# Two operands of VectorE's products moved from SBUF to PSUM in the convolutions of a graph network

## The chip, the cores and the metric

The kernel runs on one core of a Trainium2 chip. The metric is the device time of one execution in microseconds, as the median of three runs.

## The reference

A graph of 12,500 nodes with 32 features and 400,000 directed edges, sorted by target node. Two layers follow each other.

The first is a pair of Gaussian-mixture convolutions with a shortcut. For each edge and each of K Gaussians a weight is formed from three edge features, and the source node's projected features are summed at the target:

```
xg  = (x @ g).reshape(n, k, cout);  xj = xg[src]
d   = edge_attr[:, None, :] - mu[None, :, :]
w   = exp(-0.5 * sum(d * d / (EPS + sigma[None] ** 2), axis=-1))
agg = segment_sum(einsum('eko,ek->eo', xj, w), dst) / max(count, 1)
out = agg + x @ root + bias
```

Convolution 1 (five Gaussians) and the shortcut (one Gaussian) both start from x, convolution 2 (five) from the result of convolution 1; batch norms, ELU and a layer norm stand between. The second layer is a message-passing network: for each edge an MLP over both end nodes and 16 edge features, in both directions, summed at the nodes, then a node MLP and a layer norm.

## The kernel before, in words

The sum over edges is taken ahead of the projection: for each node the weighted sums of the raw source rows are built, 32 columns per Gaussian, and the projection is done once per node afterwards. `gmm_sums` (line 769) does this, called twice from `build`: "conv1" with six Gaussians (five of convolution 1, one of the shortcut) and a column that counts edges, 193 columns in all, and "conv2" with five, 160 columns. Both calls have the same loop.

The edges are taken in chunks of 512, as 128 partitions by T = 4. Some 784 chunks are needed, since each chunk belongs to one window of 128 nodes that starts at a half block. Four sets of buffers (BUFS = 4, index u) are used in turn, and each engine runs its own loop over the chunks; semaphores alone tie them:

- **SyncE** (line 801) loads source indices, target indices and three edge features of a chunk, when the product of the chunk four before has been made and its targets have been used.
- **GpSimd** (line 815) waits for the three loads and issues four indirect DMAs (line 819), each of which gathers 128 rows of 32 values from the node table in HBM to `rows`. Its indices, `srci`, lie in SBUF.
- **ScalarE** (line 887) makes `lo` (line 891), the target's number within the window, and the exponential `wgt` of the summed exponents (line 900). In conv1 it also does, once in four chunks, a count over 3125 columns that belongs to a later stage (line 897).
- **VectorE** (line 854) works one chunk in an order written out by hand: the difference to the means (858); the two additions of the window's sums into the table Z (842 and 844) for the chunk two before; the square (863); the product of the chunk before (850, `multiply`), that is each gathered row times each Gaussian's weight, 128 x 4 x K x 32, to `wx`; the scaling (867); the one-hot comparison (874) of a column table, shifted by a register, with `lo`, to `hot`, 128 x 512; and the sum over three features (877).
- **TensorE** (line 905) waits for `wx` and multiplies `hot` with `wx`, four matmuls in fp32 (eight passes in the trace) that accumulate in a PSUM tile `agg`, one of four (line 910).

The column table `col2` (0 to 127, twice) is made once at the start. `wgt` (line 789) and `col2` lie in SBUF, as do `rows`, `lo`, `dif`, `sq`, `sc`, the means `mu` and the factors `nis`. Each block begins with a clear of Z on VectorE (line 828), during which GpSimd can already gather the first four chunks.

The flow stage (9.7 to 17.4 ms) has comparable instructions, which the change does not touch: gathers and scatters by indirect DMA on lines 1292 and 1281, a one-hot comparison of the same two kinds of operands as line 874 (line 1346: column table and `lo`, both in SBUF), and a product of ranks that lie in PSUM with a one-hot matrix in SBUF (line 1350).

Of the kernel before, what the change touches and what calls it, by code (L numbers as in the profile page):

```python
# [18 lines left out]
FP32 = mybir.dt.float32  # L19
# [3 lines left out]
ALU = mybir.AluOpType  # L23
ACT = mybir.ActivationFunctionType
AX = mybir.AxisListType

P = 128
N = 12500
E = 400000
C = 32  # L30
# [8 lines left out]
T = 4  # L39
# [4 lines left out]
BUFS = 4  # L44
# [31 lines left out]
def before(i, u, bufs=2):  # L76

    return (i, u - 1) if u else (i - 1, bufs - 1)


def earlier(i, u, n, bufs=NBUFS):

    return (i, u - n) if u >= n else (i - 1, u - n + bufs)


def turns(engine, n, step, last=None, bufs=2):


    n, final = n if isinstance(n, tuple) else (n, n - 1)
    for u in range(bufs):  # L90
        step(0, u)
    with engine.Fori(1, n) as i:
        for u in range(bufs):
            step(i, u)
    if last is not None:
        last(final, bufs - 1)


def started(i):

    return not (isinstance(i, int) and i == 0)
# [112 lines left out]
def chained(engine, done):  # L214

    count = [0]

    def link(instruction):
        count[0] += 1
        instruction.then_inc(done, 1)  # L220
        engine.wait_ge(done, count[0])
    return link
# [537 lines left out]
def turns_of(engine, loops, k, bufs=BUFS):  # L760

    least, most = (n * (BUFS // bufs) for n in (MIN_TURNS[k], MAX_TURNS[k]))
    at = 4 * k + (0 if bufs == BUFS else 2)
    n = engine.snap(engine.value_load(loops[0:1, at:at + 1], min_val=least, max_val=most))
    final = engine.snap(engine.value_load(loops[0:1, at + 1:at + 2], min_val=least - 1, max_val=most - 1))
    return n, final


def gmm_sums(nc, go, tag, edge_rows, table, K, with_count, mu, nis, k0, Z, col2, row_off, row_lower, row_upper, row_shift,
# [4 lines left out]
    with ExitStack() as own:  # L774
        def each(name, shape, dt=FP32):
            return [own.enter_context(nc.sbuf_tensor(f"{tag}_{name}{u}", shape, dt)) for u in range(BUFS)]
# [4 lines left out]
        def sem2(name):  # L781
            return sem.each(name, BUFS)
# [3 lines left out]
        lo = each("lo", [P, T])  # L786
        hot = each("hot", [P, T, P])
        dif, sq, sc = each("dif", [P, T, K, D3]), each("sq", [P, T, K, D3]), each("sc", [P, T, K, D3])
        logw, wgt = each("logw", [P, T, K]), each("wgt", [P, T, K])
        wx = each("wx", [P, T, W])  # L790
        agg = [own.enter_context(nc.psum_tensor(f"{tag}_agg{u}", [P, 512], FP32)) for u in range(BUFS)]
        loaded, gathered = sem2("loaded"), sem2("gathered")
        logw_ready, w_ready, wx_ready = sem2("logw_ready"), sem2("w_ready"), sem2("wx_ready")
        agg_done, added, cleared = sem2("agg_done"), sem2("added"), sem("cleared")
# [4 lines left out]
        @block.sync  # L799
        def _(sp):  # L800
            def load(i, u):
                off = sp.value_load(row_off[0:1, bass.ds(BUFS * i + u, 1)], min_val=0, max_val=E)
                if started(i):
                    sp.wait_ge(wx_ready[u], i)
                    sp.wait_ge(lo_ready[u], i)
                    plain(sp, go)
                sp.dma_start(srci[u][:, :], s_src[bass.ds(off, CH)].rearrange("(p t) -> p t", t=T)).then_inc(loaded[u], 16)
                sp.dma_start(dsti[u][:, :], s_dst[bass.ds(off, CH)].rearrange("(p t) -> p t", t=T)).then_inc(loaded[u], 16)
                sp.dma_start(ea[u][:, :, :].rearrange("p t d -> p (t d)"),
                             s_ea3[bass.ds(off, CH), :].rearrange("(p t) d -> p (t d)", t=T)).then_inc(loaded[u], 16)  # L810
            turns(sp, turns_of(sp, loops, 0), load, bufs=BUFS)
# [13 lines left out]
        @block.vector  # L825
        def _(dve):
            link0 = chained(dve, cleared)
            link0(nc.vector.memset(Z[:, :], 0.0))
            if with_count:
                for u in range(BUFS):  # L830
                    link0(nc.vector.memset(wx[u][:, :, K * C:W], 1.0))

            def add(i, u):

                at = bass.ds(BUFS * i + u, 1)
                lower = dve.value_load(row_lower[0:1, at], min_val=0, max_val=NB)
                upper = dve.value_load(row_upper[0:1, at], min_val=0, max_val=NB)
                dve.wait_ge(agg_done[u], i + 1)
                if started(i) or u:
                    dve.wait_ge(added[u - 1], 2 * before(i, u, BUFS)[0] + 2)  # L840
                z = Z[0:HW, bass.ds(lower * ZW, W)]
                nc.vector.tensor_tensor(z, z, agg[u][0:HW, 0:W], ALU.add).then_inc(added[u], 1)  # L842
                z = Z[HW:P, bass.ds(upper * ZW, W)]
                nc.vector.tensor_tensor(z, z, agg[u][HW:P, 0:W], ALU.add).then_inc(added[u], 1)

            def multiply(i, u):

                dve.wait_ge(gathered[u], (i + 1) * 16 * T)
                dve.wait_ge(w_ready[u], i + 1)
                nc.vector.tensor_tensor(wx[u][:, :, 0:K * C].rearrange("p t (k c) -> p t k c", c=C),  # L850
                                        rows[u][:, :, :].unsqueeze(2).to_broadcast([P, T, K, C]),
                                        wgt[u][:, :, :].unsqueeze(3).to_broadcast([P, T, K, C]), ALU.mult).then_inc(wx_ready[u], 1)

            def weigh(i, u):


                dve.wait_ge(loaded[u], (i + 1) * 48)
                nc.vector.tensor_tensor(dif[u][:, :, :, :], ea[u][:, :, :].unsqueeze(2).to_broadcast([P, T, K, D3]),
                                        mu[:, k0:k0 + K, :].unsqueeze(1).to_broadcast([P, T, K, D3]), ALU.subtract).then_inc(dif_ready[u], 1)
                if started(i) or u >= 2:  # L860
                    add(*earlier(i, u, 2, BUFS))
                dve.wait_ge(dif_ready[u], i + 1)
                nc.vector.tensor_tensor(sq[u][:, :, :, :], dif[u][:, :, :, :], dif[u][:, :, :, :], ALU.mult).then_inc(sq_ready[u], 1)
                if started(i) or u:
                    multiply(*before(i, u, BUFS))
                dve.wait_ge(sq_ready[u], i + 1)
                nc.vector.tensor_tensor(sc[u][:, :, :, :], sq[u][:, :, :, :],
                                        nis[:, k0:k0 + K, :].unsqueeze(1).to_broadcast([P, T, K, D3]), ALU.mult).then_inc(sc_ready[u], 1)

                shift = dve.value_load(row_shift[0:1, bass.ds(BUFS * i + u, 1)], min_val=0, max_val=HW)  # L870
                dve.wait_ge(lo_ready[u], i + 1)
                if started(i):
                    dve.wait_ge(agg_done[u], i)
                nc.vector.tensor_tensor(hot[u][:, :, :], col2[:, bass.ds(shift, P)].unsqueeze(1).to_broadcast([P, T, P]),  # L874
                                        lo[u][:, :].unsqueeze(2).to_broadcast([P, T, P]), ALU.is_equal)
                dve.wait_ge(sc_ready[u], i + 1)
                nc.vector.tensor_reduce(logw[u][:, :, :], sc[u][:, :, :, :], AX.X, ALU.add).then_inc(logw_ready[u], 1)  # L877

            def finish(i, u):
                multiply(i, u)  # L880
                add(i, u - 1)
                add(i, u)
            turns(dve, turns_of(dve, loops, 0), weigh, finish, bufs=BUFS)

        @block.scalar
        def _(act):
            def exponent(i, u):
                act.wait_ge(loaded[u], (i + 1) * 48)
                if started(i):
                    act.wait_ge(logw_ready[u], i)  # L890
                nc.scalar.activation(lo[u][:, :], dsti[u][:, :], ACT.Identity, bias=less_first[:, bass.ds(BUFS * i + u, 1)]).then_inc(lo_ready[u], 1)
                if tally is not None and u == 0:

                    src_f, junk, thr, diff = tally
                    if started(i):
                        act.wait_ge(tallied, i)
                    nc.scalar.activation(junk, src_f, ACT.Sign, bias=thr[:, bass.ds(i, 1)], scale=-1.0,
                                         accum_out=diff[:, bass.ds(i, 1)]).then_inc(tallied, 1)
                act.wait_ge(logw_ready[u], i + 1)
                nc.scalar.activation(wgt[u][:, :, :], logw[u][:, :, :], ACT.Exp).then_inc(w_ready[u], 1)  # L900
            turns(act, turns_of(act, loops, 0), exponent, bufs=BUFS)

        @block.tensor
# [714 lines left out]
```

## Time and profile before

| | |
|---|---|
| median of three runs | 18507.26 us (18504.51 to 18507.61) |
| span of the profiled execution | 18513.2 us |
| GpSimd busy | 13053.8 us, 71% |
| TensorE busy | 10811.1 us, 58% |
| VectorE busy | 8614.0 us, 47% |
| ScalarE busy | 3283.4 us, 18% |
| block conv1 | 190 to 4545 us |
| block conv2 | 4715 to 9055 us |
| flow stage | 9700 to 17400 us |

The span runs from the first to the last instruction of one profiled execution; it stands 5.9 us above the median of the runs. Busy shares are of the span. A gather on GpSimd counts as busy while its DMA is being issued, not while the data travel.

### The profile page before, as it was taken

The numbers are of one execution on the slowest core, as the hardware profiler recorded it, in microseconds if no ns is written. First come the engines' busy times: TensorE is split into PE (matmuls) and PEld (weight loads), VectorE is DVE, ScalarE is ACT, GpSimd is POOL, SyncE is SP. The second block draws the span as 40 slices with busy tenths as digits, with TensorE's granted clock in tenths as the row PEclk, the third lists the DMA queues.
The fourth block names the chain that finished last, engine by engine and source line by source line (L and its number), as shares of the span: only waits on it lengthen the run. The fifth ranks groups of instructions, "written<-read, shape, count | busy, mean of one in ns | idle before, by whom it ended". The sixth has DMA issues, their size and how long they took to land. (4 is left out here: it accounts for less than half of the span.)

```text
span 18513.2 us, 272019 instructions
## 1 busy us (share of the span) xinstructions
PE 10811.1 (58%) x47182; PEld 8105.9 (44%) x47182; DVE 8614.0 (47%) x25189; ACT 3283.4 (18%) x10005; POOL 13053.8 (71%) x12750
## 2 busy tenths in 40 slices
PE   3554444445344444444466666666666666666698
PEld 2443333334333333333444444444444444444496
DVE  4555555555544444444533333333333333333385
ACT  1222222222000000000112222222222222222111
POOL 4777777776677777777457777777777777777600
PEclk7555555556555555555577878878878788777897
DMA  2111111112111111111021111111111111111253
GB/s 42 15 14 13 13 13 14 13 14 66 15 14 14 14 14 14 14 14 14 8 46 42 42 42 42 42 42 42 42 42 42 42 42 42 42 42 42 49 155 91
DMA packets 1841858, 629.25 MB, mean 34 GB/s; under 512 B 1581058, under 2 KB 1684546, under 8 KB 1840904
## 3 DMA queue, kind: packets, MB, share of 16 engines
q0 software_dynamic: 401408, 414.69, 10.1%
q1 hardware_dynamic: 1437326, 214.02, 7.4%
q10 hardware_dynamic: 3098, 0.29, 0.0%
q14 instruction: 20, 0.16, 0.0%
q8 instruction: 6, 0.10, 0.0%
HBM read 512.13 MB, written 149.54 MB: 36 GB/s over the span
## 5 line engine op out<-in xcount | busy, mean ns | idle before, releaser
L910 PE MATMUL conv_agg<-conv_wx,conv_hot 128*128 128x193 f32 (+1 forms) x12544 | 4126.0, 508 | 4651.8 <-DVE conv_wx L850 4651.8
L910 PEld LDWEIGHTS conv_agg<-conv_wx,conv_hot 128*128 128x128 f32 x12544 | 3417.9, 319 | 5359.2 <-DVE conv_wx L850 4044.8
L819 POOL DMA_INDIRECT conv_rows<-in_x,conv_srci x3136 | 3383.5, 1079 | 1031.1 <-issue 934.0
L819 POOL DMA_INDIRECT conv_rows<-h_rows,conv_srci x3136 | 3369.0, 1074 | 1047.7 <-issue 940.3
L1281 POOL DMA_INDIRECT backward_rows<-flow_bwd,flow_idx x3136 | 3245.2, 1035 | 957.2 <-issue 954.5
L1292 POOL DMA_INDIRECT flow_qp<-qp_rows,flow_srci x3136 | 3011.2, 960 | 1116.4 <-issue 886.2
L1439 PE MATMUL flow_hid_p<-flow_qp,ident 128*128 128x512 f32 x1568 | 1200.8, 857 | 1834.3 <-DMA flow_qp<-qp_rows,flow_srci 1830.0
L850 DVE TENSOR_TENSOR conv_wx<-conv_rows,conv_wgt 128x768 f32<-128x768 f32 (+1 forms) x1568 | 1405.9, 897 | 1188.6 <-DMA conv_rows<-h_rows,conv_srci 766.2
L842 DVE TENSOR_TENSOR Z<-Z,conv_agg 64x193 f32 (+1 forms) x1568 | 518.3, 331 | 2947.2 <-PE conv_agg L910 2945.6
L900 ACT ACTIVATE conv_wgt<-conv_logw 128x24 f32<-128x24 f32 (+1 forms) x1568 | 346.2, 221 | 7266.4 <-DVE conv_logw L877 7266.4
L1415 PE MATMUL flow_sum_p<-flow_hot,flow_fwd 128*65 128x128 f32 x6272 | 1110.0, 335 | 824.2 <-ACT flow_fwd L1372 824.2
L1386 ACT ACTIVATE flow_hot_t<-flow_hot_p 128x512 f32<-128x512 f32 x784 | 468.1, 597 | 6223.2 <-PE flow_hot_p L1424 6223.2
L1350 DVE TENSOR_TENSOR flow_sel<-flow_rank_p,flow_hot_s 128x392 f32<-128x392 f32 x784 | 444.5, 567 | 1970.8 <-PE flow_rank_p L558 1968.5
L1415 PEld LDWEIGHTS flow_sum_p<-flow_hot,flow_fwd 128*65 128x65 f32 x6272 | 879.1, 171 | 1066.8 <-issue 1065.5
L1439 PEld LDWEIGHTS flow_hid_p<-flow_qp,ident 128*128 128x128 f32 x1568 | 291.4, 232 | 1975.3 <-DMA flow_qp<-qp_rows,flow_srci 1970.8
L874 DVE TENSOR_TENSOR conv_hot<-col,conv_lo 128x512 f32<-128x512 f32 x1568 | 1079.9, 689 | 1.8 <-issue 1.1
L1436 PEld LDWEIGHTS flow_hid_p<-flow_pq_win,flow_hot_t 128*128 128x128 f32 x6272 | 859.5, 197 | 486.5 <-issue 486.5
L1434 PE MATMUL flow_hid_p<-wc,flow_ea_t 128*128 128x512 f32 x1568 | 1060.8, 765 | 0.0
L1436 PE MATMUL flow_hid_p<-flow_pq_win,flow_hot_t 128*128 128x128 f32 x6272 | 831.2, 276 | 0.0
L1322 DVE TENSOR_TENSOR YHF<-YHF,flow_sum_p 65x64 f32 x784 | 170.4, 217 | 1299.5 <-PE flow_sum_p L1415 669.1
L1515 PE MATMUL bwd_sum_p<-bwd_hot,bwd_rows 128*65 128x128 f32 x6976 | 763.8, 273 | 17.8 <-DVE bwd_hot L1486 17.8
L1515 PEld LDWEIGHTS bwd_sum_p<-bwd_hot,bwd_rows 128*65 128x65 f32 x6976 | 763.3, 138 | 18.3 <-DVE bwd_hot L1486 18.3
(247 smaller groups left out, 13509.7 us busy)
## 6 DMA issues: line engine op xcount, KB each, us to landing
bwd_rows<-backward_rows SPq DMA_DIRECT2D x436, 264.0 KB
conv_rows<-in_x,conv_srci POOLq DMA_INDIRECT x3136
conv_rows<-h_rows,conv_srci POOLq DMA_INDIRECT x3136
flow_qp<-qp_rows,flow_srci POOLq DMA_INDIRECT x3136
backward_rows<-flow_bwd,flow_idx POOLq DMA_INDIRECT x3136
conv_srci<-edges_src SPq DMA_DIRECT2D x1568, 2.0 KB
conv_dsti<-edges_dst SPq DMA_DIRECT2D x1568, 2.0 KB
conv_ea<-edges_ea SPq DMA_DIRECT2D x1568, 6.0 KB
```

Source lines behind the costliest of these rows:

```text
L819: pool.indirect_dma_start(out=rows[u][:, j, :], out_offset=None, in_=table[:, :], in_offset=bass.IndirectOffsetOnAxis(ap=srci[u][:, j:j + ...
L842: nc.vector.tensor_tensor(z, z, agg[u][0:HW, 0:W], ALU.add).then_inc(added[u], 1)
L850: nc.vector.tensor_tensor(wx[u][:, :, 0:K * C].rearrange("p t (k c) -> p t k c", c=C), rows[u][:, :, :].unsqueeze(2).to_broadcast([P, T, K ...
L874: nc.vector.tensor_tensor(hot[u][:, :, :], col2[:, bass.ds(shift, P)].unsqueeze(1).to_broadcast([P, T, P]), lo[u][:, :].unsqueeze(2).to_br ...
L910: last = nc.tensor.matmul(agg[u][:, 0:W], hot[u][:, j, :], wx[u][:, j, :], start=(j == 0), stop=(j == T - 1))
L1281: pool.indirect_dma_start(out=bwd_dram[:, :], out_offset=bass.IndirectOffsetOnAxis(ap=idx[u][:, j:j + 1].bitcast(U32), axis=0), in_=bwd[u] ...
L1292: pool.indirect_dma_start(out=qp[u][:, j, :], out_offset=None, in_=qp_dram[:, :], in_offset=bass.IndirectOffsetOnAxis(ap=srci[u][:, j:j + ...
L1415: last = nc.tensor.matmul(sum_p[u][0:FW, 0:P], fwd[u][:, j, :], hot[u][:, j, :], start=(j == 0), stop=(j == T - 1))
L1434: nc.tensor.matmul(hid_p[u][:, :], ea_t[u][:, :], wt["wc"][:, :, :].rearrange("p t h -> p (t h)"), start=True, stop=False)
L1436: nc.tensor.matmul(hid_p[u][:, j * 2 * H:(j + 1) * 2 * H], hot_t[u][:, j, :], pq_win[u][:, :], start=False, stop=False, skip_group_check=True)
L1439: nc.tensor.matmul(hid_p[u][:, :], ident[:, :], qp[u][:, :, :].rearrange("p t h -> p (t h)"), start=False, stop=True).then_inc(hid_done[u], 1)
L1515: last = nc.tensor.matmul(sum_p[u][0:FW, 0:P], rows[u][:, j, 0:FW], hot[u][:, j, :], start=(j == 0), stop=(j == TS - 1))
```

## The change

The Gaussian weights `wgt` and a copy of the column table are put into PSUM banks in both calls of `gmm_sums`. The four `wgt` buffers share two banks, even and odd u. The copy `col2_p` has a bank of its own and is made on VectorE ahead of the clear of Z. With the four `agg` tiles, seven banks are in use. The exponential on ScalarE (line 900) writes PSUM, the product (850) and the comparison (874) read one operand each from PSUM. Loops, order and waits are the same, but for the one wait behind the copy.

```diff
-        logw, wgt = each("logw", [P, T, K]), each("wgt", [P, T, K])
+        logw = each("logw", [P, T, K])
         wx = each("wx", [P, T, W])
         agg = [own.enter_context(nc.psum_tensor(f"{tag}_agg{u}", [P, 512], FP32)) for u in range(BUFS)]
+        wgt_p = [own.enter_context(nc.psum_tensor(f"{tag}_wgt_p{n}", [P, 512], FP32)) for n in range(2)]
+        wgt = [wgt_p[u % 2][:, (u // 2) * T * K:(u // 2 + 1) * T * K].rearrange("p (t k) -> p t k", k=K) for u in range(BUFS)]
+        col2_p = own.enter_context(nc.psum_tensor(f"{tag}_col2_p", [P, 512], FP32))
...
             link0 = chained(dve, cleared)
+            link0(nc.vector.tensor_copy(col2_p[:, 0:2 * P], col2[:, :]))
             link0(nc.vector.memset(Z[:, :], 0.0))
...
-                                        wgt[u][:, :, :].unsqueeze(3).to_broadcast([P, T, K, C]), ALU.mult).then_inc(wx_ready[u], 1)
+                                        wgt[u].unsqueeze(3).to_broadcast([P, T, K, C]), ALU.mult).then_inc(wx_ready[u], 1)
...
-                nc.vector.tensor_tensor(hot[u][:, :, :], col2[:, bass.ds(shift, P)].unsqueeze(1).to_broadcast([P, T, P]),
+                nc.vector.tensor_tensor(hot[u][:, :, :], col2_p[:, bass.ds(shift, P)].unsqueeze(1).to_broadcast([P, T, P]),
...
-                nc.scalar.activation(wgt[u][:, :, :], logw[u][:, :, :], ACT.Exp).then_inc(w_ready[u], 1)
+                nc.scalar.activation(wgt[u], logw[u][:, :, :], ACT.Exp).then_inc(w_ready[u], 1)
```

## Rows read from the trace of the kernel before

**Rows 1.** The page: busy by engine; groups: busy, mean ns | idle before, releaser

```profile
PE 10811.1 (58%) x47182; PEld 8105.9 (44%) x47182; DVE 8614.0 (47%) x25189; ACT 3283.4 (18%) x10005; POOL 13053.8 (71%) x12750
...
L819 POOL DMA_INDIRECT conv_rows<-in_x,conv_srci x3136 | 3383.5, 1079 | 1031.1 <-issue 934.0
L819 POOL DMA_INDIRECT conv_rows<-h_rows,conv_srci x3136 | 3369.0, 1074 | 1047.7 <-issue 940.3
```

**Rows 2.** Stretches: busy time (instructions) of PE, PEld, DVE, ACT, POOL, then clock

```profile
190.00:4545.00 4355.00, 2165.31 (x6272) 1771.13 (x6272) 2301.16 (x6275) 936.26 (x1960) 3383.45 (x3136) 0.57 0.13 14
...
4715.00:9055.00 4340.00, 1960.20 (x6272) 1646.80 (x6272) 2152.97 (x6273) 373.54 (x1568) 3369.01 (x3136) 0.50 0.13 14
```

**Rows 3.** Timeline late in the first convolution, GpSimd, then VectorE: start, duration, [idle before]

```profile
3001.95 0.95 POOL L819 DMA_INDIRECT conv_rows<-in_x,conv_srci  x1 [0.30 <-issue]
3003.21 1.66 POOL L819 DMA_INDIRECT conv_rows<-in_x,conv_srci  x1 [0.30 <-issue]
...
3003.09 0.96 DVE L850 TENSOR_TENSOR conv_wx<-conv_rows,conv_wgt 128x768 f32<-128x768 f32 x1 [0.50 <-DMA conv_rows<-in_x,conv_srci]
...
3004.11 0.68 DVE L874 TENSOR_TENSOR conv_hot<-col,conv_lo 128x512 f32<-128x512 f32 x1
```

**Rows 4.** Timeline of the first gathers, during the first clear of Z

```profile
194.32 0.95 POOL L819 DMA_INDIRECT conv_rows<-in_x,conv_srci  x1 [0.30 <-issue]
...
209.31 0.94 POOL L819 DMA_INDIRECT conv_rows<-in_x,conv_srci  x1 [0.30 <-issue]
```

**Rows 5.** Timeline in the flow stage, one gather beside each of two comparisons

```profile
9391.25 0.69 DVE L1346 TENSOR_TENSOR flow_hot<-col,flow_lo 128x512 f32<-128x512 f32 x1 [0.20 <-issue]
9391.34 1.50 POOL L1281 DMA_INDIRECT backward_rows<-flow_bwd,flow_idx  x1 [0.30 <-issue]
...
9416.76 0.57 DVE L1350 TENSOR_TENSOR flow_sel<-flow_rank_p,flow_hot_s 128x392 f32<-128x392 f32 x1 [3.73 <-PE flow_rank_p L558]
...
9416.81 0.98 POOL L1281 DMA_INDIRECT backward_rows<-flow_bwd,flow_idx  x1 [0.30 <-issue]
```

**Rows 6.** Stretches, line 850 alone: length, busy (count), clock, DMA share, GB/s

```profile
211.00:953.00 742.00, 139.86 (x147) 0.54 0.14 15
2000.00:4540.00 2540.00, 433.17 (x449) 0.59 0.12 13
5000.00:9050.00 4050.00, 609.13 (x733) 0.50 0.13 14
```

**Rows 7.** Timeline early in the first convolution: one whole turn from product to product

```profile
301.48 0.95 DVE L850 TENSOR_TENSOR conv_wx<-conv_rows,conv_wgt 128x768 f32<-128x768 f32 x1
302.16 1.09 POOL L819 DMA_INDIRECT conv_rows<-in_x,conv_srci  x1 [0.30 <-issue]
...
302.49 2.94 PE L910 MATMUL conv_agg<-conv_wx,conv_hot 128*128 128x193 f32 x8 [2.19 <-DVE conv_wx L850]
...
305.69 0.35 DVE L842 TENSOR_TENSOR Z<-Z,conv_agg 64x193 f32 x1 [2.21 <-PE conv_agg L910]
...
306.46 0.23 DVE L863 TENSOR_TENSOR conv_sq<-conv_dif 128x72 f32<-128x72 f32 x1
306.61 0.95 DVE L850 TENSOR_TENSOR conv_wx<-conv_rows,conv_wgt 128x768 f32<-128x768 f32 x1
```

**Rows 8.** Groups of instructions, 6000 to 6600 us (second convolution), line 850

```profile
L850 DVE TENSOR_TENSOR conv_wx<-conv_rows,conv_wgt 128x640 f32<-128x640 f32 x108 | 89.8, 832 | 106.7 <-DMA conv_rows<-h_rows,conv_srci 106.7
```

**Rows 9.** Timeline, the first and the last product of the first convolution

```profile
211.00 0.96 DVE L850 TENSOR_TENSOR conv_wx<-conv_rows,conv_wgt 128x768 f32<-128x768 f32 x1
...
4541.55 0.96 DVE L850 TENSOR_TENSOR conv_wx<-conv_rows,conv_wgt 128x768 f32<-128x768 f32 x1 [5.18 <-DMA conv_rows<-in_x,conv_srci]
```

**Rows 10.** Groups of instructions, 220 to 820 us (first convolution), lines 844 and 863

```profile
L844 DVE TENSOR_TENSOR Z<-Z,conv_agg 64x193 f32 x119 | 42.7, 359 | 3.7
...
L863 DVE TENSOR_TENSOR conv_sq<-conv_dif 128x72 f32<-128x72 f32 x119 | 27.8, 233 | 3.8
```

**Rows 11.** Groups of instructions of VectorE before 190 us, a 512-column copy

```profile
L455 DVE COPY Z<-windows_wide_p 128x512 f32<-128x512 f32 (+1 forms) x2 | 1.1, 566 | 5.9 <-PE windows_wide_p L483 5.9
```

## The prediction

> **What bounds the kernel now.** I read the page first, for the busiest engine: GpSimd, 71% of the span, and a good half of that is the gathers of the two convolutions, 3136 in each, 1.079 and 1.074 us on average [rows 1]. Then the stretches of time: the blocks the change touches are 190 to 4545 and 4715 to 9055 us, 47% of the span, with TensorE busy half the time and VectorE too [rows 2]. In both, GpSimd's idle time is nearly all "issue", some 0.30 us ahead of each gather [rows 1]: it waits for nothing, so it sets the pace. The stages outside these blocks are left alone.
>
> Then one turn in the timeline. A chunk has four gathers. Most take 0.94 us; one takes 1.66. That one started at 3003.21, 0.12 us into the product of line 850 (3003.09 to 4.05), and ended at 4.87, 0.82 us after the product's end [rows 3]. A gather that starts inside this product seems to stand still until the product is over. The first gathers run before there is any product: from 194.32 to 209.31 twelve of them start, 1.249 us apart [rows 4]. So a chunk of undisturbed gathers takes 4 x 1.249 = 5.00 us. Counting products in stretches of time gives the real pace: 2540/449 = 5.66 us late in the first convolution, 4050/733 = 5.53 in the second, but 742/147 = 5.05 in the first 742 us [rows 6].
>
> Why is the beginning faster? There GpSimd is ahead (it gathered four chunks during the clear of Z), and the product starts as soon as VectorE is free, late in a gather; the gather then takes 1.09 instead of 1.66 us [rows 7]. There the pace is set by a ring: product 0.95, TensorE's eight passes 2.94, two additions, the square, next product, 301.48 to 306.61 = 5.13 us [rows 7]. The mean of 5.05 is a little less since the granted clock is not always the lower level (0.54 against 0.50) [rows 6]. Later GpSimd's lead is used up, the product starts when its last gather lands, and the next chunk's second gather falls fully into it.
>
> **What the change does.** Line 850 now reads its weights, and line 874 its column table, from PSUM; each then has one input in SBUF instead of two. Is the second SBUF input what blocks the gather? The flow stage has both kinds. A comparison with both inputs in SBUF, 0.69 us long, holds a gather that starts 0.09 us into it: 1.50 us. A product of 0.57 us with one input in PSUM has a gather starting 0.05 us into it: 0.98 us [rows 5]. The Trainium skill, "SBUF — State Buffer", section "Who interferes with whom", says that a VectorE instruction with two SBUF inputs contends with a GpSimd instruction that reads SBUF, and one with at most one does not; by that rule, the trace agrees.
>
> **The sum.** The profiled execution spans 18513.2 us, 5.9 above the median of the runs shown, 18507.3. I take the saving off the median.
>
> Second convolution: GpSimd sets the pace. Is anything else too slow? The product waits 106.7/108 = 0.99 us for its gathers in each turn [rows 8], so the ring there closes in 5.53 - 0.99 = 4.54 us, below 5.00. The 3136 gathers fall from 3369.0 us [rows 1] to 3136 x 0.944 = 2960, with 0.944, a value between the 0.94 and 0.95 of free ones [rows 3, 4]; the gaps stay. Saving 409 us. Bounds: nothing, up to 3369.0 - 3136 x 0.94 = 421.
>
> First convolution: the ring is at 5.05, above 5.00, so it becomes the bound and the gathers wait for buffers. Between first and last product lie 4541.55 - 211.00 = 4330.6 us [rows 9]; with 783 steps of 5.05, 3954. Saving 376 us. If TensorE's clock rose oftener (0.59 late in this block [rows 6]), the ring would be under 5.00 and the saving 4330.6 - 783 x 5.00 = 416. I take 376, because the beginning is the state closest to the changed one: undisturbed GpSimd, ring full. The lower bound is again nothing.
>
> Small two-input instructions stay (lines 858, 863, 867, some 0.23 us each [rows 7]). The gather of 3003.21 was held from 0.13 us after its start on (0.95 - 0.82 of work were left) [rows 3], so these can hold it by at most 0.23 - 0.13 = 0.10 us; taken as nothing, because they do not regularly coincide; the bound is one per chunk, 78 us a convolution. In the first, the lead of GpSimd covers it.
>
> PSUM as a source: additions of 193 columns out of PSUM take 0.359 us, squares of 72 columns out of SBUF 0.233 [rows 10], or 0.126 us for 121 more columns, 1.04 ns each, with no step for PSUM. So both keep their durations. No row shows PSUM read with each value repeated (32 times in line 850). From below I see no gain: the product is 0.95 us for 768 columns, the same rate. From above see the first rival. The Trainium skill, "VectorE: DVE Perf Modes", section on the TRN2 errata, speaks against the change: 58 fixed cycles for an SBUF source and 120 for a PSUM one at 0.96 GHz, an estimated 0.065 us more per instruction. By it the ring would be 5.115 and the time 51 us more; no such step shows in the rows [rows 10].
>
> The exponential (line 900) writes PSUM; nothing waits for it until the next turn's product, some 3 us later, which is its cover. Line 874 lies while TensorE works: VectorE waits 2.21 us there [rows 7]. The new copy of 256 columns runs once per block ahead of Z's clear; 512 columns took 0.566 us [rows 11], so under 1.2 us for both; I take 1. The weights of buffers 0 and 2 share a bank, but the exponential of one comes two turns from the product of the other. No DMA or queue is moved.
>
> Sum: 409 + 376 - 1 = 784; 18507.3 - 784 = 17723 us, -4.2%.
>
> **Rivals.**
> - *Repeated reads of PSUM are slow* (the one on the other side). Its place is line 850, inside the ring. If x is added to the product, the turns are 5.05 + x and the greater of 5.00 and 4.54 + x; they equal the present sum of 4330.6/783 + 5.53 = 11.06 at x = 0.73 us, near two cycles per column instead of one (768 x 1.04 ns = 0.80). There it decides. At three cycles (x = 1.60 and 1.33 us) turns are 6.65 and 5.87: 784 x (1.60 + 0.87) = 1936 above my sum, 19660 us. Line 874 would grow by 1.07 us, inside the 2.21 of waiting. For it: no row shows the pattern. Against: every PSUM row runs at one column per cycle.
> - *It isn't the second input that blocks.* If the length of a VectorE instruction or its writing holds the gather, nothing changes: 18507. For it only that no instruction as long as the product is seen with one SBUF input; against it [rows 5]. The same Trainium skill section also infers that a tensor_tensor takes only the read interface, and that building descriptors needs the write interface, so gathers would not feel line 850 at all; the rows contradict that [rows 3, 5].
> - *A remainder stays*: small instructions or line 874 meet gathers, 0.2 to 0.4 us per chunk, in the second convolution mostly: 17723 + 784 x 0.3 = 17960.
> - *Both at the gathers' pace*: 17723 - 40 = 17683; this is inside my case.
>
> **Chances and range.** My case 0.86 (17683 to 17723, with the bounds of 51 and 78 us up to 17852), remainder 0.06, no effect 0.04, slow PSUM reads 0.04, of which half end slower. A measurement of this kernel tells about 0.2% from no change, 37 us. Faster 0.94, same 0.04, slower 0.02. The range is 17660 to 17870: my case with its bounds and some 20 us on both sides.
>
> **What would show it.** Right: gathers of line 819 at 0.94 to 0.96 us on average in both blocks; in the first, the product with hardly any idle time ahead of it and about 5.05 us apart, GpSimd waiting for loads; in the second, products 5.0 us apart, with 0.4 to 0.5 us of waiting for the gathers; lines 850 and 874 as long as before; stages outside unchanged. Wrong: gathers of 1.5 us beside line 850 (the input isn't the cause), line 850 above 1.6 us (slow PSUM), or gathers slightly long throughout (remainder).

## The result, and the profile after

The changed kernel takes 17593.0 us (median; 17592.0 to 17593.8) against 18505.9: a ratio of 0.951, 95% interval 0.949 to 0.952. Forecast were 17723 us and at least 17660. The direction was right, and so was the reason given for the held gathers; the gain was 913 us instead of 784. The profiled execution spans 17591.3 us, 921.9 less than the one of before (the profiled spans stand 7.3 us above the median before and 1.7 us below it after, which makes the 9 us between 913 and 922).

The page after, busy time by engine and the gathers' groups (columns as in [rows 1]):

```profile
PE 10503.8 (60%) x47182; PEld 7859.5 (45%) x47182; DVE 8641.2 (49%) x25191; ACT 3272.4 (19%) x10005; POOL 12134.6 (69%) x12750
...
L1285 POOL DMA_INDIRECT backward_rows<-flow_bwd,flow_idx x3136 | 3156.2, 1006 | 957.3 <-issue 954.7
...
L822 POOL DMA_INDIRECT conv_rows<-h_rows,conv_srci x3136 | 2958.9, 944 | 1048.5 <-issue 913.2
L822 POOL DMA_INDIRECT conv_rows<-in_x,conv_srci x3136 | 2962.1, 945 | 1031.1 <-issue 937.1
```

The gathers fell from 3383.5 and 3369.0 us [rows 1] to 2962.1 and 2958.9; none is held any more. But the scatters of the flow stage, whose code is untouched, fell too. Before, they were:

```profile
L1281 POOL DMA_INDIRECT backward_rows<-flow_bwd,flow_idx x3136 | 3245.2, 1035 | 957.2 <-issue 954.5
```

That is 89 us that the prediction didn't have. Late in the first convolution, a gather beside the product and the comparison (timeline of GpSimd, then of VectorE; compare [rows 3]):

```profile
2503.38 0.94 POOL L822 DMA_INDIRECT conv_rows<-in_x,conv_srci  x1 [0.30 <-issue]
...
2502.81 0.95 DVE L854 TENSOR_TENSOR conv_wx<-conv_rows,conv_wgt_p 128x768 f32<-128x768 f32 x1
...
2503.82 0.68 DVE L878 TENSOR_TENSOR conv_hot<-conv_col_p,conv_lo 128x512 f32<-128x512 f32 x1
```

The gather starts 0.57 us into the product and takes 0.94 us. Another starts 0.12 us into its product, just as the held one of [rows 3] did, and takes 0.94 us as well, where that one took 1.66:

```profile
2513.28 0.95 DVE L854 TENSOR_TENSOR conv_wx<-conv_rows,conv_wgt_p 128x768 f32<-128x768 f32 x1
2513.40 0.94 POOL L822 DMA_INDIRECT conv_rows<-in_x,conv_srci  x1 [0.30 <-issue]
```

Product and comparison last as long as before. The pace of the products (stretches, line 854 alone, columns as in [rows 6]), and the first and last product of the first convolution:

```profile
211.00:953.00 742.00, 142.62 (x150) 0.65 0.14 15
2000.00:4100.00 2100.00, 400.98 (x420) 0.63 0.14 15
4736.00:8200.00 3464.00, 569.97 (x694) 0.50 0.14 15
```

```profile
210.40 0.96 DVE L854 TENSOR_TENSOR conv_wx<-conv_rows,conv_wgt_p 128x768 f32<-128x768 f32 x1
...
4120.09 0.95 DVE L854 TENSOR_TENSOR conv_wx<-conv_rows,conv_wgt_p 128x768 f32<-128x768 f32 x1 [5.09 <-DMA conv_rows<-in_x,conv_srci]
```

Turns are 2100/420 = 5.00 us in the first convolution and 3464/694 = 4.99 in the second: both at the gathers' pace. From first to last product the first convolution takes 3909.7 us, 421 less than 4330.6 [rows 9]. The three parts, 421 + (3369.0 - 2958.9 = 410) + 89 = 920, are the difference of the spans within 2 us.

Two things had to be explained: why the first convolution isn't bound by its ring, and why the flow stage became shorter.

### The profile page after: what moved, and what is told of

It reads as the page before. It is cut to its first block and busy times, and to the rows that moved or that the text cites. A ratio compares the mean times of both kernels' runs of the same rounds, so it can differ in the third digit from the quotient of the medians.

```text
span 17591.3 us, 272021 instructions
## 1 busy us (share of the span) xinstructions
PE 10503.8 (60%) x47182; PEld 7859.5 (45%) x47182; DVE 8641.2 (49%) x25191; ACT 3272.4 (19%) x10005; POOL 12134.6 (69%) x12750
## 5 line engine op out<-in xcount | busy, mean ns | idle before, releaser
L914 PE MATMUL conv_agg<-conv_wx,conv_hot 128*128 128x193 f32 (+1 forms) x12544 | 3938.8, 489 | 4009.2 <-DVE conv_wx L854 4009.2
L914 PEld LDWEIGHTS conv_agg<-conv_wx,conv_hot 128*128 128x128 f32 x12544 | 3262.3, 307 | 4685.1 <-DVE conv_wx L854 3540.4
L1285 POOL DMA_INDIRECT backward_rows<-flow_bwd,flow_idx x3136 | 3156.2, 1006 | 957.3 <-issue 954.7
L822 POOL DMA_INDIRECT conv_rows<-h_rows,conv_srci x3136 | 2958.9, 944 | 1048.5 <-issue 913.2
L822 POOL DMA_INDIRECT conv_rows<-in_x,conv_srci x3136 | 2962.1, 945 | 1031.1 <-issue 937.1
L854 DVE TENSOR_TENSOR conv_wx<-conv_rows,conv_wgt_p 128x768 f32<-128x768 f32 (+1 forms) x1568 | 1392.5, 888 | 529.3 <-DMA conv_rows<-h_rows,conv_srci 361.9
L1419 PE MATMUL flow_sum_p<-flow_hot,flow_fwd 128*65 128x128 f32 x6272 | 1029.9, 317 | 824.9 <-ACT flow_fwd L1376 824.9
L904 ACT ACTIVATE conv_wgt_p<-conv_logw 128x24 f32<-128x24 f32 (+1 forms) x1568 | 301.5, 192 | 6437.2 <-DVE conv_logw L881 6437.2
L878 DVE TENSOR_TENSOR conv_hot<-conv_col_p,conv_lo 128x512 f32<-128x512 f32 x1568 | 1079.0, 688 | 1.1 <-issue 1.1
L1438 PE MATMUL flow_hid_p<-wc,flow_ea_t 128*128 128x512 f32 x1568 | 991.9, 719 | 0.0
```

The costliest lines, as they stand in the source:

```text
L822: pool.indirect_dma_start(out=rows[u][:, j, :], out_offset=None, in_=table[:, :], in_offset=bass.IndirectOffsetOnAxis(ap=srci[u][:, j:j + ...
L878: nc.vector.tensor_tensor(hot[u][:, :, :], col2_p[:, bass.ds(shift, P)].unsqueeze(1).to_broadcast([P, T, P]), lo[u][:, :].unsqueeze(2).to_ ...
L914: last = nc.tensor.matmul(agg[u][:, 0:W], hot[u][:, j, :], wx[u][:, j, :], start=(j == 0), stop=(j == T - 1))
L1285: pool.indirect_dma_start(out=bwd_dram[:, :], out_offset=bass.IndirectOffsetOnAxis(ap=idx[u][:, j:j + 1].bitcast(U32), axis=0), in_=bwd[u] ...
L1419: last = nc.tensor.matmul(sum_p[u][0:FW, 0:P], fwd[u][:, j, :], hot[u][:, j, :], start=(j == 0), stop=(j == T - 1))
L1438: nc.tensor.matmul(hid_p[u][:, :], ea_t[u][:, :], wt["wc"][:, :, :].rearrange("p t h -> p (t h)"), start=True, stop=False)
```

## The experiments

Twelve kernels, in three groups of four; each group shared its runs of the kernel before (medians 18485, 18516 and 18519 us, in the order of the groups), and the ratios are to these. Single runs of the kernel before lie between 18468 and 18587 us, so small gains are read from the stages. Turns of the convolutions are lengths of a stretch over the count of products in it. Turns of the flow stage go from its first to its last comparison, 783 steps: 8146.9 us or 10.40 a turn before, 8058.9 or 10.29 with the change.

**One operand at a time.** Weights alone (bank and copy of the column table are left out):

```diff
-                nc.vector.tensor_tensor(hot[u][:, :, :], col2_p[:, bass.ds(shift, P)]...
+                nc.vector.tensor_tensor(hot[u][:, :, :], col2[:, bass.ds(shift, P)]...
```

> Weights in PSUM, column table left in SBUF (line 874 has two SBUF inputs again, no copy). My theory, that a gather which starts inside a VectorE instruction with two SBUF inputs stands still from 0.13 us after its start until that instruction ends: the product no longer blocks, the comparison starts about 0.9 us after the product and lasts 0.69, and the third gather of a chunk starts 1.36 us after the product, so it is held at most 0.1 us; turns of 5.00 to 5.1 us in both blocks, total 17600 to 17700. Rival (the remainder of the prediction, both operands matter about equally): gathers of 1.3 us or more beside line 874, total near 18050.

17880 us, ratio 0.967 (0.965 to 0.969). Timeline of GpSimd, then VectorE, in the first convolution:

```profile
3003.66 1.18 POOL L821 DMA_INDIRECT conv_rows<-in_x,conv_srci  x1 [0.30 <-issue]
...
3002.33 0.95 DVE L852 TENSOR_TENSOR conv_wx<-conv_rows,conv_wgt_p 128x768 f32<-128x768 f32 x1
...
3003.34 0.68 DVE L876 TENSOR_TENSOR conv_hot<-col,conv_lo 128x512 f32<-128x512 f32 x1
```

The product lets gathers pass, and the comparison, with two SBUF inputs, holds the third gather until 4.84, 0.82 us after its end at 4.02: the same 0.82 as behind the product in [rows 3]. I had expected at most 0.1 us for it, since I took the third gather to start later. In the second convolution the busy time of the gathers is 3009.0 us, 50 above the change's; in the first it is 3114.2, 152 above. Most of the remaining 85 us is the flow stage, at 10.40 us a turn here: its scatters are busy for 3238.3 us, 82 above the change's. The total misses the expected range; the rule of the held gather stood, the place of the gathers in the turn was guessed.

Column table alone:

```diff
-        wgt = [wgt_p[u % 2][...] for u in range(BUFS)]
+        wgt = [t[:, :, :] for t in each("wgt", [P, T, K])]
```

> Column table in PSUM, weights left in SBUF (line 850 has two SBUF inputs again). My theory: the product is what blocks, so gathers of 1.4 to 1.7 us stay, turns of 5.5 to 5.66 us as before, total 18400 to 18510. Rival (both matter about equally): total near 18050.

18369 us, ratio 0.994 (0.992 to 0.996), under the expected range. Gathers 3349.2 and 3355.3 us busy, so nearly nothing is gained in the convolutions; most of the gain is the flow stage again, 10.29 us a turn. So with the product in SBUF nearly the whole cost stays; the comparison adds to it only once the product no longer holds gathers, as the weights alone showed (152 and 50 us).

**Where does the flow stage's gain come from?** Banks allocated and column copied, but both operands read from SBUF:

```diff
-                nc.vector.tensor_tensor(hot[u][:, :, :], col2_p[:, bass.ds(shift, P)]...
+                nc.vector.tensor_tensor(hot[u][:, :, :], col2[:, bass.ds(shift, P)]...
-        wgt = [wgt_p[u % 2][...] for u in range(BUFS)]
+        wgt = [t[:, :, :] for t in each("wgt", [P, T, K])]
```

> Both operands in SBUF as before, but the PSUM banks are allocated and the column table is copied to one, unused. It asks why the flow stage, whose code the change leaves alone, became 88 us shorter (10.40 to 10.29 us a turn). Theory A (the flow stage sits near an edge: its comparison starts 0.1 us before or just after a scatter, and what state it enters with decides): convolutions as before, flow stage either 10.40 or 10.29, total 18420 or 18505. Theory B (places of tiles in SBUF or PSUM in the flow stage differ): flow stage at 10.29 us a turn, total 18420. If the flow stage stays at 10.40, B has nothing for it.

18390 us, ratio 0.995 (0.993 to 0.996). Flow stage at 10.29 with slow convolutions, so their speed is not the cause. The change in the first convolution alone:

```diff
+        psum = with_count
+        wgt = ([wgt_p[u % 2][...] for u in range(BUFS)]
+               if psum else [t[:, :, :] for t in each("wgt", [P, T, K])])
...
+ ... (col2_p if psum else col2)[:, bass.ds(shift, P)] ...
```

> The change in the first convolution alone; the second reads both operands from SBUF. Convolution 1 at 4.99 us a turn, its last product some 420 us earlier than before; convolution 2 at 5.51 as before. Total 18505 - 421 = 18085 if the flow stage stays at 10.40 us a turn (its state comes from the second convolution or from nothing before), 17995 if it goes to 10.29 (its state is handed down from the time or the clock at which it begins).

17993 us, ratio 0.973 (0.971 to 0.975), the lower of the two cases. The two convolutions don't act on each other. Then banks without a new instruction, an instruction without new banks, and an instruction behind the flow stage:

```diff
+        spare = [own.enter_context(nc.psum_tensor(f"{tag}_spare{n}", [P, 512], FP32)) for n in range(3)]
```

> The kernel before, with three PSUM banks allocated in each convolution and not used, no instruction more. If the place of PSUM tiles makes the difference, the flow stage goes to 10.29 us a turn and the total to 18410; if not, it stays at 10.40 and the total equals that of the kernel before.

```diff
+            link0(nc.vector.tensor_copy(wx[0][:, 0, 0:P], col2[:, 0:P]))
             link0(nc.vector.memset(Z[:, :], 0.0))
```

> The kernel before, with one more VectorE instruction at the head of each convolution (a copy of 128 columns within SBUF, no PSUM bank more, its result overwritten later). So far the flow stage ran at 10.40 us a turn without the column table's bank and copy (before, weights alone) and at 10.29 with them (the change, column alone, both unused, first convolution alone). If the additional instruction makes the difference (the programs behind it lie elsewhere, or the time is shifted), the flow stage goes to 10.29 and the total to 18420 or a little less; if the PSUM bank does, it stays at 10.40 and 18490.

```diff
                 nc.vector.memset(hid[u][H:H + 1, :], 1.0).then_inc(one_set, 1)
+                nc.vector.memset(flow_s[u][:, 0:P], 0.0).then_inc(one_set, 1)
```

> The kernel before, with two small VectorE instructions behind the flow stage (clears at the head of the node MLP). With one VectorE instruction more ahead of each convolution the flow stage ran at 10.29 us a turn, and in every second turn its comparison (line 1346) started 0.11 us later behind the same register instruction. If what counts is where VectorE's program for the flow stage lies (instructions ahead of it), the flow stage stays at 10.40 and the total equals that of the kernel before; if the number of instructions of the whole program counts, it goes to 10.29 and 18420.

Banks: 18512 us, ratio 1.000 (0.999 to 1.001). Instruction ahead: 18423 us, 0.995 (0.993 to 0.996). Instruction behind: 18519 us, 1.001 (0.999 to 1.002). It is the instruction ahead (a copy at the head of each of the two convolutions). Groups of instructions from 10000 to 16000 us, the flow stage's comparison, one fence each: before, change, spare banks, instruction ahead.

```profile
L1346 DVE TENSOR_TENSOR flow_hot<-col,flow_lo 128x512 f32<-128x512 f32 x576 | 398.8, 692 | 124.1 <-issue 123.7
```

```profile
L1350 DVE TENSOR_TENSOR flow_hot<-col,flow_lo 128x512 f32<-128x512 f32 x583 | 408.1, 700 | 158.8 <-issue 158.8
```

```profile
L1347 DVE TENSOR_TENSOR flow_hot<-col,flow_lo 128x512 f32<-128x512 f32 x576 | 398.9, 693 | 124.0 <-issue 123.6
```

```profile
L1347 DVE TENSOR_TENSOR flow_hot<-col,flow_lo 128x512 f32<-128x512 f32 x582 | 408.3, 702 | 158.2 <-issue 158.2
```

The idle time ahead of the comparison is 124/576 = 0.215 us or 158/583 = 0.27, in two sorts of kernel and nothing between. The 0.06 us are an average: in every second turn the idle time is 0.19 or 0.30 us, in the others it is 0.24 in both sorts. What this does is seen in one turn of before (timeline) and one of after:

```profile
12557.84 0.69 DVE L1346 TENSOR_TENSOR flow_hot<-col,flow_lo 128x512 f32<-128x512 f32 x1 [0.19 <-issue]
12557.95 1.48 POOL L1281 DMA_INDIRECT backward_rows<-flow_bwd,flow_idx  x1 [0.30 <-issue]
```

```profile
11650.29 1.02 POOL L1285 DMA_INDIRECT backward_rows<-flow_bwd,flow_idx  x1 [0.30 <-issue]
11650.31 0.71 DVE L1350 TENSOR_TENSOR flow_hot<-col,flow_lo 128x512 f32<-128x512 f32 x1 [0.30 <-issue]
```

Before, the comparison starts 0.11 us ahead of the scatter and holds it (1.48 us). After, it starts 0.11 us later behind its predecessors (0.30 instead of 0.19 us of idle time), hence 0.02 us after the scatter, which passes (1.02 us). A delay makes the kernel faster. Such a meeting is not in every turn: in the trace of before 172 of the 3136 scatters last over 1.4 us, in that of the change none.

Two further controls. The change with one more copy at the head of each convolution:

```diff
+            link0(nc.vector.tensor_copy(wx[0][:, 0, 0:P], col2[:, 0:P]))
             link0(nc.vector.memset(Z[:, :], 0.0))
```

> The change, with one more VectorE instruction (a copy of 128 columns in SBUF) at the head of each convolution. If the place of VectorE's program decides about the 0.11 us in front of the flow stage's comparison, it can go either way again: 10.29 us a turn and 17594, or 10.40 and 17680. If only the presence of an instruction ahead counts, it stays at 10.29.

17595 us, ratio 0.950 (0.948 to 0.953): stays at 10.29, which leaves both readings open, that an instruction ahead is enough or that the place of VectorE's program decides. And the kernel before with the flow stage's two comparisons reading PSUM (the column table is copied to a bank at the head of the stage):

```diff
-                nc.vector.tensor_tensor(hot_s[u][:, :, :], col[:, 1:NB + 1]...
+                nc.vector.tensor_tensor(hot_s[u][:, :, :], col2_p[:, 1:NB + 1]...
-                nc.vector.tensor_tensor(hot[u][:, :, :], col2[:, bass.ds(shift, P)]...
+                nc.vector.tensor_tensor(hot[u][:, :, :], col2_p[:, bass.ds(shift, P)]...
```

> The kernel before, with the flow stage's two comparisons alone reading their column table from PSUM (convolutions untouched). If the flow stage's 10.40 us come from scatters held by line 1346, they go to 10.25 as in the change with the same edit, wherever VectorE's program lies: total 18507 - 784 x 0.15 = 18390. If some other thing about the place of the program costs the 0.1 us, a turn stays at 10.35 or above.

18400 us, ratio 0.993 (0.991 to 0.996); 8029.2/783 = 10.25 us a turn. Its comparison has the short idle time, 126.6/584 = 0.217 us:

```profile
L1349 DVE TENSOR_TENSOR flow_hot<-flow_col_p,flow_lo 128x512 f32<-128x512 f32 x584 | 404.0, 692 | 126.6 <-issue 126.6
```

So the place in time no longer matters once the comparison has one SBUF input: the held scatters are the whole cost. They are busy for 3127.0 us against 3245.2 before, 118 less, and the time is 119 less. The same edit on top of the change:

> The change, and the two comparisons of the flow stage read their column table from a PSUM bank too (lines 1340 and 1346 of the kernel before). My theory: scatters are no longer held, a turn falls from 10.29 us to 4 x (0.96 + 0.305) + 4 x (0.98 + 0.305) = 10.20, the total to 17593 - 784 x 0.09 = 17520. Rival: the edge in the flow stage is not one of blocked scatters (0.98 to 1.06 us already), turns stay at 10.29 and the total at 17593.

17565 us (17564 to 17567), ratio 0.948 (0.946 to 0.950), the fastest of all: 28 us below the change, not 73. Scatters average 0.997 us and gathers 0.961: the first two scatters of each group of four take 1.02 and 1.00 us and the others 0.98, with nothing to hold them. My floor of 10.20 us a turn was too low, it is 10.25. That is the same as in the kernel before with this edit, though the idle time ahead of the comparison is the long one here and the short one there.

**The ring of the first convolution.** The two additions in the other order:

```diff
-                z = Z[0:HW, bass.ds(lower * ZW, W)]
-                nc.vector.tensor_tensor(z, z, agg[u][0:HW, 0:W], ALU.add).then_inc(added[u], 1)
                 z = Z[HW:P, bass.ds(upper * ZW, W)]
                 nc.vector.tensor_tensor(z, z, agg[u][HW:P, 0:W], ALU.add).then_inc(added[u], 1)
+                z = Z[0:HW, bass.ds(lower * ZW, W)]
+                nc.vector.tensor_tensor(z, z, agg[u][0:HW, 0:W], ALU.add).then_inc(added[u], 1)
```

> The change, with the two additions in the other order (upper half first). In the changed kernel the product starts 0.12 us later behind the square than before (0.27 instead of 0.15 us from start to start), so that a turn of the ring at the lower clock is 5.25 instead of 5.13 us; at the same time the granted clock in the first convolution is 0.64 instead of 0.57. Theory A: the product is held because the PSUM operand read before it (second addition, partitions 64 to 127) starts at other partitions; with the lower half last neither the square nor the product is held, the ring is 5.0 to 5.05 us at the lower clock, the granted clock falls to 0.57 or less since TensorE is busier, and turns stay at 5.00, total within 20 us of 17593. Rival: a PSUM operand costs the 0.12 us whatever came before; the product still starts 0.27 us behind the square, the ring stays at 5.1 or above.

17590 us, ratio 0.950 (0.948 to 0.951). VectorE's timeline of the change, then of this kernel:

```profile
304.42 0.36 DVE L848 TENSOR_TENSOR Z<-Z,conv_agg 64x193 f32 x1
304.81 0.23 DVE L867 TENSOR_TENSOR conv_sq<-conv_dif 128x72 f32<-128x72 f32 x1
305.08 0.95 DVE L854 TENSOR_TENSOR conv_wx<-conv_rows,conv_wgt_p 128x768 f32<-128x768 f32 x1
```

```profile
304.76 0.35 DVE L848 TENSOR_TENSOR Z<-Z,conv_agg 64x193 f32 x1
305.03 0.22 DVE L867 TENSOR_TENSOR conv_sq<-conv_dif 128x72 f32<-128x72 f32 x1
305.18 0.94 DVE L854 TENSOR_TENSOR conv_wx<-conv_rows,conv_wgt_p 128x768 f32<-128x768 f32 x1
```

In the change the square starts 0.39 us behind the addition and the product 0.27 behind the square; with the order swapped, 0.27 and 0.15. Two starts of 0.12 us each are won by the order of partitions alone; the rival falls. The Trainium skill, "VectorE: DVE Perf Modes", section "Two Vector instructions with no wait between them", has a model that fits: an instruction is held until all before it have ended when its input from a memory starts at another group of 32 partitions than the last input read from that memory. By that model, the trace agrees: the addition read last was at partitions 64 to 127, or 0 to 63 after the swap, in PSUM (which bears on the product, 0.27 or 0.15 us) and in SBUF (which bears on the square, 0.39 or 0.27). The total hardly moves, since the gathers set the pace. The clock was 0.61, not 0.57 or less (stretches, product alone):

```profile
211.00:953.00 742.00, 141.89 (x150) 0.62 0.14 15
2000.00:4000.00 2000.00, 378.76 (x400) 0.61 0.14 15
```

And the ring lengthened by one small instruction:

```diff
                 dve.wait_ge(dif_ready[u], i + 1)
+                nc.vector.tensor_tensor(sc[u][:, :, :, :], dif[u][:, :, :, :], dif[u][:, :, :, :], ALU.mult)
```

> The change, with one more product of 128x72 (128x60) on VectorE ahead of the square, in the ring of the first convolution (its result is overwritten). It makes the ring 0.15 to 0.23 us longer, 5.40 to 5.48 us at TensorE's lower clock. Theory A (the first convolution is at the gathers' pace because the clock is high in about a quarter of the turns, each of which is 1.0 us shorter, and the ring then averages just under 5.00): turns of the first convolution rise by 0.1 to 0.2 us, +80 to +150 us, unless the clock rises with them; the second convolution, whose ring has 0.3 us to spare, stays at 4.99. Rival (the clock gives back what the ring loses): both stay at 4.99 and the granted clock of the first goes above 0.64.

17688 us, ratio 0.955 (0.953 to 0.958). The total lies in the range of theory A, but the time was not lost in the first convolution, where theory A puts it:

```profile
211.00:953.00 742.00, 143.22 (x150) 0.65 0.14 15
2000.00:4000.00 2000.00, 381.00 (x399) 0.65 0.14 15
```

The first convolution stays at 2000/399 = 5.01 us a turn; the flow stage is back at 10.40, with the short idle time ahead of its comparison, 125.2/577 = 0.217:

```profile
L1351 DVE TENSOR_TENSOR flow_hot<-col,flow_lo 128x512 f32<-128x512 f32 x577 | 399.5, 692 | 125.2 <-issue 124.6
```

With the copy still ahead of the convolutions and one instruction more inside their loop, the flow stage went back to the short idle time. So an instruction ahead is not enough by itself. The time at which the stage begins does not decide either: its first comparison starts at 8542 us here and at 8539 in the change, at 9371 before and at 9367 with the instruction ahead, each time once with the short idle time and once with the long one. Read by its total alone, this run would have pointed to the wrong stage.

## Why the prediction was right or wrong

- *The gathers are held by the product's second SBUF input*: right, shown by taking one operand at a time, and by the flow stage's comparison with and without it. "It isn't the second input" is out: the product is as long as before and still writes SBUF.
- *Second convolution*, -409 us: the gathers' busy time fell by 410.
- *First convolution*, -376 us: the term was mis-sized, 421 measured. The step "the ring is at 5.05, above 5.00, so it becomes the bound" failed. It took the ring's mean from the beginning of the kernel before, with a granted clock of 0.54. In the changed kernel the ring at the lower level (1.2 GHz) is even longer, 0.27 instead of 0.15 us between square and product, but the clock is granted at the higher level (2.4 GHz) oftener, 0.65 in the same stretch. A turn at either level, in the changed kernel's timeline of VectorE and TensorE:

```profile
2013.25 0.95 DVE L854 TENSOR_TENSOR conv_wx<-conv_rows,conv_wgt_p 128x768 f32<-128x768 f32 x1
2014.26 2.94 PE L914 MATMUL conv_agg<-conv_wx,conv_hot 128*128 128x193 f32 x8 [2.31 <-DVE conv_wx L854]
2018.50 0.95 DVE L854 TENSOR_TENSOR conv_wx<-conv_rows,conv_wgt_p 128x768 f32<-128x768 f32 x1
...
2023.64 0.95 DVE L854 TENSOR_TENSOR conv_wx<-conv_rows,conv_wgt_p 128x768 f32<-128x768 f32 x1
2024.73 1.57 PE L914 MATMUL conv_agg<-conv_wx,conv_hot 128*128 128x193 f32 x8 [2.28 <-DVE conv_wx L854]
2027.49 0.95 DVE L854 TENSOR_TENSOR conv_wx<-conv_rows,conv_wgt_p 128x768 f32<-128x768 f32 x1
```

  That is 5.25 us and 3.85 us, 1.4 less (ahead of the last run I had put it at 1.0). So the ring averages below the gathers' 5.00, and VectorE waits for gathers some of the time: from 2000 to 4000 us the product has 82.4/400 = 0.21 us of idle time ahead of it on average. With the lengthened ring it is 46.8/399 = 0.12, so more than half of the added 0.15 us came out of this waiting. The clock went the same way: 0.61 in that stretch with the shorter ring, 0.62 to 0.64 in the four kernels that have the change's own first convolution, 0.65 with the longer ring. These steps are hardly larger than the differences between equal loops, so that the clock makes up for the ring is likely and not shown; why it is higher here than at the beginning of the kernel before stays open. The case "both at the gathers' pace" stood in my range at 17683.
- *No step for a PSUM source*: the product lasts 0.955 us against 0.962, and repeated reads of PSUM are not slow. The Trainium skill, "VectorE: DVE Perf Modes", section on the TRN2 errata, has 120 fixed cycles for a PSUM source and 58 for an SBUF one, by which the product would be an estimated 0.065 us longer; this trace disagrees. But the start of the product can cost 0.12 us more, depending on what VectorE read last from PSUM. I had not looked for a cost between instructions.
- *A remainder of small two-input instructions*: none; gathers average 0.944 and 0.945 us.
- *"The stages outside these blocks are left alone"*: wrong, and this put the result outside the range: with the first convolution's miss alone it would have been near 17680. Between the profiled executions the miss is 922 - 784 = 138 us, of which 89 are scatters of the flow stage and 45 the first convolution; between the medians it is 129. That the 89 us came as a gain was luck. The new copy ahead of each clear of Z (one VectorE instruction) changed when the flow stage's comparison starts by 0.11 us in every second turn, just over the edge from holding the scatter to not holding it. Shown: one SBUF copy in its place does the same, three PSUM banks don't, instructions behind the stage don't, and a comparison from PSUM takes the sensitivity away. Not shown: what makes the 0.11 us. That it comes from where VectorE's instructions lie would be compatible with all twelve kernels, but none tests it directly.

## What to carry to other kernels

Where GpSimd's indirect DMAs set the pace, look for ones that last longer than the rest, and for a VectorE instruction with two SBUF inputs under them; giving it one input from PSUM frees them at no cost in its own duration. Don't assume that a stage with unchanged code keeps its time: where two engines meet at an edge of 0.1 us, one instruction ahead of it can be worth 0.5% either way, so compare stage by stage before giving a difference to an edit. Removing the contention is better than being lucky on the right side of it: the flow stage's comparisons from PSUM make it 17565 us.

## What the runs showed of the hardware

A gather held by VectorE ends 0.82 us after the holding instruction does, behind the product and the comparison alike (1.66 and 1.18 us in total); a scatter held by the flow stage's comparison ends 0.90 us after it. VectorE's start behind another instruction is 0.12 us later when it reads from partition 0 on and the last input from the same memory began at partition 64. An additional VectorE instruction far ahead moved the start of another by 0.11 us in every second turn of a loop of 784. At an equal pace of 5.00 us a turn in the first convolution the granted clock was between 0.61 and 0.65, the highest with the longest path around TensorE.
